# A gated cross-attention and expert block: the first group's chain reordered, group keys one step later, eight buffers for returned rows

### What is the reference?

```python
q, k, v = split_heads(layernorm(x) @ Wq + bq), split_heads(ctx @ Wk + bk), split_heads(ctx @ Wv + bv)
idx = top_k(norm(q, axis=-1), 32)             # half of the positions, for each head
attn = softmax(q[idx] @ k[idx].T / sqrt(8))   # among the chosen positions only
full[idx] = attn @ v[idx]                     # zero elsewhere
x = x + tanh(g_xattn) * (full @ Wo + bo)
h = layernorm(x)
y = expert_shared(h) + sum(w[e] * expert_e(h) for e in top2(softmax(h @ wr.T + rb)))
x = x + tanh(g_ffn) * y
```

### What was edited?

The first group: its normalisation and the copy of its transposed rows go from ScalarE to VectorE; its keys are copied by ScalarE before its queries instead of after its values; a dummy Exp stands at ScalarE's start; the constants are built by VectorE earlier, and half of the batch-selection table by ScalarE; its selection mask is transposed after its first scores. Statistics of the second group move behind the first group's transposes. TensorE gets further dummy products (8, 16 and 8) between the first group's products. Every later group's key product and key copies come one step later. The rows that come back have eight buffers, four over the keys, two over `probT` and two over `vblk`, and all sixteen loads are issued ahead of the first store.

```diff
-STATS_AT, NORM_AT, KEYS_AT, ... = -16, -10, (-9, -8), ...
+STATS_AT, NORM_AT, KEYS_AT, ... = -16, -10, (-8, -7), ...
+KEYS_OWN, STATS_OWN, SELT_OWN, QMASK_OWN = {0: -9, 1: 1}, {1: -6}, {0: 0}, {0: 1}
+KEYS_COPY_OWN = {0: -9, 1: 2}
...
-        back = kquad[:]....rearrange("p (s k m d) -> p s k m d", s=NYB, k=2, m=NT)
+        back = [space.rearrange("p (s k m d) -> p s k m d", k=2, m=NT, d=D)[:, i]
+                for space, n in ((kquad..., 4), (probT..., 2), (vblk..., 2)) for i in range(n)]
...
+        def groups_at(t, at, own={}):
+            return [g for g in range(NG) if own.get(g, GB * g + at) == t]
...
-            for u in range(NYB):
+            for u in range(NG):
                 load_back(u)
             for u in range(NG):
                 store(u)
-                if u + NYB < NG:
-                    load_back(u + NYB)
...
+            def first_use():              # ScalarE, ahead of its steps
+                act.wait_ge(c_warm, 1)
+                act.activation(unused[:], ones[:, 0:1], ACT.Exp)
+            def first_picks():            # ScalarE, at XT_AT
+                act.wait_ge(c_quad, 1)
+                act.copy(quadpick[:, 0:NQUICK], picked[:, 0:NQUICK]...).then_inc(c_quick, 1)
...
-                if t == VALUE_AT:
-                    for half in range(2):
-                        keys(0, half)
                 for half in range(2):
-                    for g in groups_at(t, KEYS_AT[half]):
-                        if g >= 1:
-                            keys(g, half)
+                    for g in groups_at(t, KEYS_AT[half], KEYS_COPY_OWN):
+                        keys(g, half)
...
+            def norm_at_once():           # VectorE, at NORM_AT
+                dve.wait_ge(shift_ok, 1)
+                for m in range(NT):
+                    i = dve.tensor_scalar(xn[:, m], xg[:, 0, m], rstd[:, m:m + 1], shift[:, m:m + 1], ALU.mult,
+                                          ALU.add)
+                i.then_inc(xn_ok, 1)
+            def norm_copy_at_once():      # VectorE, at XT_AT
+                dve.wait_ge(xnT_ps, 1)
+                dve.tensor_copy(xnT[:], bank[5][:]).then_inc(xnT_ok, 1)
...
+            def keep_warm(n):             # TensorE
+                for _ in range(n):
+                    pe.matmul(bank[2][:, 0:P], ones[:], ones[:], start=True, stop=True)
...
+                if t == LENGTH_AT:
+                    keep_warm(16)
...
+                if t == HALF_AT[0]:
+                    keep_warm(8)
-                for g in groups_at(t, SELT_AT):
+                for g in groups_at(t, SELT_AT, SELT_OWN):
                     select_transpose(g)
-                for g in groups_at(t, KEYS_AT[0]):
+                for g in groups_at(t, KEYS_AT[0], KEYS_OWN):
                     key_matmul(g)
                     if g == 0:
                         value_matmul(g)
+                        keep_warm(8)
```

More of the change, by code:

```diff
@@ L30 @@
 NYR = 3
-NYB = 4
 VW = DK + 1
@@ L49 @@
 NWARM = 40
+NQUICK = 4
 NPT = 4
 assert U % 8 == 0 and U // 8 == 4
-STATS_AT, NORM_AT, KEYS_AT, XT_AT, QUERY_AT, VALUE_AT, LENGTH_AT = -16, -10, (-9, -8), -7, -6, -5, -5
+STATS_AT, NORM_AT, KEYS_AT, XT_AT, QUERY_AT, VALUE_AT, LENGTH_AT = -16, -10, (-8, -7), -7, -6, -5, -5
 TOP_AT, HALF_AT, CHOSEN_AT, SELT_AT, QMASK_AT, EXPAND_AT, BIAS_AT = -4, (-4, -3), -3, -2, -1, -3, -8
@@ L104, in gated_block @@
         picked = sb("picked", [P, GB, 4])
+        unused = sb("unused", [P, 1])
         quadmask = sb("quadmask", [P, 4])
@@ L229, in gated_block @@
         hg = sb("hg", [P, HS, T])
-        back = kquad[:].rearrange("p g j t -> p (g j t)").rearrange("p (s k m d) -> p s k m d", s=NYB, k=2, m=NT)
+        back = [space.rearrange("p (s k m d) -> p s k m d", k=2, m=NT, d=D)[:, i]
+                for space, n in ((kquad[:].rearrange("p g j t -> p (g j t)"), 4),
+                                 (probT[:].rearrange("p s t -> p (s t)"), 2),
+                                 (vblk[:].rearrange("p g n x v -> p (g n x v)")[:, 0:2 * 2 * NT * D], 2))
+                for i in range(n)]
         ysb = sb("ysb", [P, 2, T])
@@ L253, in gated_block @@
         put = [sem(f"put{k}") for k in range(NYR)]
-        back_in = [sem(f"back_in{k}") for k in range(NYB)]
+        back_in = [sem(f"back_in{u}") for u in range(NG)]
         c_ident = sem("c_ident")
@@ L261, in gated_block @@
         c_quad = sem("c_quad")
+        c_quick = sem("c_quick")
         c_route = sem("c_route")
@@ L361, in gated_block @@
         TAB = 18
-        def groups_at(t, at):
-            g, off = divmod(t - at, GB)
-            return [g] if off == 0 and 0 <= g < NG else []
+        def groups_at(t, at, own={}):
+            return [g for g in range(NG) if own.get(g, GB * g + at) == t]
         def router_at(t, at, last_at):
@@ L424, in load_back @@
             def load_back(u):
-                if u >= NYB:
-                    sp.wait_ge(all_ok, u - NYB + 1)
                 for k in range(2):
-                    sp.dma_start(back[:, u % NYB, k],
+                    sp.dma_start(back[u][:, k],
                                  yscr[k * N + u * GT:k * N + (u + 1) * GT, :].rearrange("(p m) d -> p m d", m=NT)
-                                 ).then_inc(back_in[u % NYB], 16)
+                                 ).then_inc(back_in[u], 16)
             def clear(k):
@@ L595, in chosen @@
                 if g >= 1:
-                    gp.wait_ge(selT_ps, g)
-                gp.tensor_scalar(seld[:], src.unsqueeze(1).broadcast_to([P, 2, L]), 0.0, None,
-                                 ALU.is_lt).then_inc(seld_ok, 1)
+                    kept_queries(g)
                 gp.wait_ge(bias_ok, g + 1)
@@ L603, in chosen, with kept_queries @@
                                  quadmask[:].unsqueeze(2).broadcast_to([P, 4, L]), ALU.mult).then_inc(mask_ok, 1)
+                if g == 0:
+                    kept_queries(g)
+            def kept_queries(g):
+                if g >= 1:
+                    gp.wait_ge(selT_ps, g)
+                gp.tensor_scalar(seld[:], rest[:, 3].unsqueeze(1).broadcast_to([P, 2, L]), 0.0, None,
+                                 ALU.is_lt).then_inc(seld_ok, 1)
             def weights_lo(e):
@@ L642, in add_all @@
                 gp.wait_ge(fin_ok, u + 1)
-                gp.tensor_tensor(fin[:, u], fin[:, u], back[:, u % NYB, 0], ALU.add).then_inc(all_ok, 1)
+                gp.tensor_tensor(fin[:, u], fin[:, u], back[u][:, 0], ALU.add).then_inc(all_ok, 1)
             sum_mask()
@@ L652, in _ @@
                     chosen(g)
-                for g in groups_at(t, STATS_AT):
+                for g in groups_at(t, STATS_AT, STATS_OWN):
                     inverse_deviation(g)
@@ L661, in _ @@
                         add_bias(g)
-                if t == EXPAND_AT + 1:
+                if t == 0:
                     route_masks()
@@ L685, in _ @@
             act.dma_start(wr_sb[:, 0:E], wrT).then_inc(wr_in, 16)
+            def first_use():
[3 more added lines that the diff above has]
+                act.wait_ge(c_quad, 1)
+                act.copy(quadpick[:, 0:NQUICK], picked[:, 0:NQUICK].unsqueeze(3)
+                         .broadcast_to([P, NQUICK, 4, L])).then_inc(c_quick, 1)
             def weights_hi(e):
@@ L812, in slot @@
                     y_copy(i - 1)
+            first_use()
             for t in range(FIRST, LAST + 1):
@@ L827, in _ @@
                 for g in groups_at(t, XT_AT):
-                    norm_copy(g)
+                    if g >= 1:
+                        norm_copy(g)
                 for g in groups_at(t, QUERY_AT):
@@ L835, in _ @@
                     value_copy(g)
-                if t == VALUE_AT:
-                    for half in range(2):
-                        keys(0, half)
                 for half in range(2):
-                    for g in groups_at(t, KEYS_AT[half]):
-                        if g >= 1:
-                            keys(g, half)
+                    for g in groups_at(t, KEYS_AT[half], KEYS_COPY_OWN):
+                        keys(g, half)
+                if t == XT_AT:
+                    first_picks()
                 for hv in range(2):
@@ L846, in _ @@
                 for g in groups_at(t, NORM_AT):
-                    first_norm(g)
+                    if g >= 1:
+                        first_norm(g)
                 for g in router_at(t, PICK_AT, LAST_PICK_AT):
@@ L896, in masks @@
                                   ALU.add).then_inc(c_quad, 1)
-                dve.wait_ge(c_quad, 2)
-                dve.tensor_copy(quadpick[:], picked[:].unsqueeze(3).broadcast_to([P, GB, 4, L])).then_inc(c_quad, 1)
             def once():
+                dve.wait_ge(c_quad, 1)
+                dve.tensor_copy(quadpick[:, NQUICK:], picked[:, NQUICK:].unsqueeze(3)
+                                .broadcast_to([P, GB - NQUICK, 4, L])).then_inc(c_quad, 1)
                 dve.wait_ge(row_got, 16)
@@ L1132, in add_back @@
             def add_back(u):
```

(24 more changed lines are left out.)

### Where does the old version spend its time?

One profiled execution on the slowest core, in us unless ns is written; L12 is line 12 of the kernel. 1 busy time (PEld: TensorE's weight loads), 2 busy tenths in 40 slices (PEclk: granted clock), 3 DMA queues, 4 the chain that ended last, 5 costly groups with the idle time before them and its releaser, 6 DMA issues.

```text
span 491.8 us, 9852 instructions
## 1 busy us (share of the span) xinstructions
PE 446.8 (91%) x3161; PEld 315.6 (64%) x3161; DVE 389.9 (79%) x1139; ACT 267.1 (54%) x504; POOL 268.2 (55%) x361
## 2 busy tenths in 40 slices
PE   5599989898998999998879899999999999999950
PEld 4378767677776767676555667667666676666720
DVE  7488888999999889997867778787787777876661
ACT  2779787878888797656423333334333343333310
POOL 5665273678776858866454004454544545546353
PEclk9599999999999999999989999999999999999985
DMA  7059995313131311211014606556465564631294
GB/s 208 1 185 390 400 406 195 102 47 130 63 88 38 100 71 36 77 33 47 18 39 136 216 1 222 164 202 202 168 220 169 200 209 160 222 108 38 86 321 133
DMA packets 33379, 71.93 MB, mean 146 GB/s; under 512 B 5168, under 2 KB 16688, under 8 KB 33328
## 3 DMA queue, kind: packets, MB, share of 16 engines
q1 hardware_dynamic: 27744, 60.69, 35.7%
q0 software_dynamic: 4864, 10.27, 6.3%
q10 hardware_dynamic: 720, 0.34, 0.4%
HBM read 38.16 MB, written 33.11 MB: 145 GB/s over the span
## 4 chain that ended last, share of the span: by engine, by line
PE 51%; DVE 17%; issue 16%; POOL 10%; ACT 3%; DMA 1%; POOLq 0%; ACTq 0%; DVEq 0%
PE bank L1384 15%; PE bank L1399 9%; POOL yscr L636 8%; PE bank L1265 7%; PE bank L1289 4%; DVE mx L940 3%; PE bank L1276 3%; PE bank L1202 2%; PE bank L1267 2%; PE bank L1360 2%; PE bank L1412 1%; POOL x L643 1%; DVE prob L944 1%; PE bank L1221 1%; PE bank L1321 1%
## 5 line engine op out<-in xcount | busy, mean ns | idle before, releaser
L636 POOL DMA_INDIRECT yscr<-yrow,goes x88 | 84.2, 957 | 113.1 <-DVE yrow L1128 93.0
L1384 PE MATMUL bank<-jhi,wbuf 128*128 128x512 f32 (+1 forms) x264 | 106.1, 442 | 1.4 <-DVE hg L1115 1.4
L1109 DVE SCALAR_TENSOR_TENSOR tg<-tg,bank 128x512 f32<-128x512 f32 (+1 forms) x90 | 61.0, 678 | 45.2 <-ACT tg L797 45.2
L797 ACT ACTIVATE tg<-bank 128x512 f32<-128x512 f32 (+1 forms) x90 | 53.7, 596 | 49.6 <-PE bank L1384 43.8
L1265 PE MATMUL bank<-kquad,qexp 128*128 128x256 f32 x256 | 75.0, 389 | 0.7 <-DVE prob L944 0.7
L628 POOL DMA_INDIRECT xscr<-xrow,rows_to x64 | 63.4, 990 | 21.3 <-issue 15.3
L1115 DVE TENSOR_TENSOR hg<-tg,bank 128x512 f32<-128x512 f32 (+1 forms) x90 | 61.7, 686 | 3.1
L803 ACT COPY ysb<-bank 128x512 f32<-128x512 f32 x30 | 17.6, 586 | 81.9 <-PE bank L1399 81.9
L1399 PE MATMUL bank<-hg,wdbuf 128*128 128x512 f32 x132 | 60.3, 592 | 0.0
L1384 PEld LDWEIGHTS bank<-jhi,wbuf 128*128 128x128 f32 (+1 forms) x264 | 47.4, 180 | 17.4 <-issue 5.3
L1265 PEld LDWEIGHTS bank<-kquad,qexp 128*128 128x128 f32 x256 | 41.3, 195 | 24.7 <-issue 16.6
(11 more groups left out here) (198 smaller groups left out, 823.4 us busy)
## 6 DMA issues: line engine op xcount, KB each, us to landing
wbuf<-wscr SPq DMA_DIRECT2D x22, 704.0 KB, 4.1
xscr<-xrow SPq DMA_DIRECT2D x28, 548.0 KB, 7.9
xbuf<-xscr SPq DMA_DIRECT2D x22, 274.0 KB, 3.7
wscr<-wbuf SPq DMA_DIRECT2D x7, 704.0 KB, 4.0
wdbuf<-in_wd SPq DMA_DIRECT2D x22, 192.0 KB, 4.3
kquad<-yscr SPq DMA_DIRECT2D x16, 256.0 KB, 3.8
raw<-in_wraw SPq DMA_DIRECT2D x8, 352.0 KB, 6.6
xg<-in_x SPq DMA_DIRECT2D x8, 256.0 KB, 6.1
```

What stands on the lines that cost most here:

```text
L636: gp.indirect_dma_start(out=yscr, out_offset=bass.IndirectOffsetOnAxis(ap=goes[:, j, k:k + 1].bitcast(U32), axis=0), in_=yrow[:, j % NYR, ...
L797: act.activation(tg[0:w, n % 2], bank[n % 2][0:w, :], ACT.Tanh, scale=0.5).then_inc(t_ok, 1)
L1109: dve.scalar_tensor_tensor(ag[0:w, n % 2], tg[0:w, n % 2], 1.0, bank[n % 2][0:w, :], ALU.add, ALU.mult).then_inc(a_ok, 1)
L1384: last = pe.matmul(bank[bk_][0:w, :], wt[:, off + o:off + o + w], xx[:, i % NXS], start=k == 0, stop=k == 2)
```

### What were the times without the change?

| what | value |
|---|---|
| median of three runs | 495.78 us (495.26 to 495.79) |
| profiled execution, its own time | 493.53 us |
| its span in the profile | 491.8 us |
| TensorE busy (PE) | 446.8 us, 91% |
| VectorE busy (DVE) | 389.9 us, 79% |
| ScalarE busy (ACT) | 267.1 us, 54% |
| GpSimd busy (POOL) | 268.2 us, 55% |
| TensorE busy and granted clock, 0 to 12 us | 7.07 us, 1.00 |
| the same, 12 to 24 us | 6.95 us, 0.51 |
| the same, 24 to 36 us | 12.00 us, 0.92 |
| the same, 48 to 90 us | 40.42 us, 1.00 |
| the same, 160 to 300 us | 128.81 us, 0.99 |
| the same, 472 to 492 us | 2.02 us, 0.61 |
| softmax shift of a batch on VectorE (L940, L944), mean of each | 675 ns, 691 ns |

### What did the forecast say?

Three places were taken to count: the first group's chain, TensorE's waits in attention, and loads, adds and stores taking turns at the end. 6 + 2 + 4 = 12 us, cut to 11 for middle waits: 484.8 us, between 481.0 and 489.5 us.

### Faster or slower?

Change in run time: -0.37%.

The changed kernel takes 493.09 us (median of 20 runs, 491.36 to 496.03) against 495.08 us of the kernel before in the same runs (493.48 to 496.71). The ratio is 0.9963 with a 95% interval of 0.9945 to 0.9981: 0.4% faster, 2.0 us, where 11 us were forecast. The profiled execution took 491.54 us with a span of 489.8 us, also 2.0 us less than the span before.

What follows compares the result with a forecast made beforehand.

Steps and rivals of the forecast that it cites:

- 6 us at the start: First 24 us: shortening the first group's chain, which nothing overlaps, brings the first scores 6 us sooner.
- 2 us inside attention: Attention steps: TensorE's key products no longer wait for the selection mask VectorE copies in the same step; about 2 us back.
- 4 us at the end: Last 28 us: with all loads queued at once the adds follow one another and the last starts 4 us sooner.
- 1 us that waits of the middle would take: Between start and end: some of the start's gain is lost in waits, so 11 us is forecast instead of 12.
- have slack enough: Attention steps: statistics, keys and queries can bear the change of steps, so about 2 us come back.
- The term for table load, copies and normalisation: Start: 1.28 us table load and 2.78 us key copies off the chain, 0.8 us saved on normalisation; about 4.9 us.
- put it, with the clock, at 1 us: Start: mask transpose and second group's key product leave the stretch before the first scores, dummy products hold the clock; 1 us.
- the dummy products would hold the clock up: Start, TensorE: dummy products keep the clock up; counted within the 1 us more put on the start.
- the loads' round trips: End: loads five to eight wait for a buffer and a round trip, delaying the last adds; removing this gives 4 us.
- the loads queued ahead of the stores: End, rival: sixteen loads ahead of stores in one queue, plus a halved clock as attention begins; 497 us, slower 0.04.

### Why was the prediction wrong?

It had the sign and not the size: 11 us forecast, 2.0 us measured. The forecast was made of 6 us at the start, 2 us inside attention and 4 us at the end, less 1 us that waits of the middle would take. In the traces the changed kernel was 3.6 us ahead at the first scores, lost 2.8 us in one wait, won 1.1 us over the rest of attention and 0.24 us behind it, which makes about the 2.0 us. The largest shortfall is thus the end, some 3.8 us; the start was 2.4 us short, and the one wait took 1.8 us more than the whole allowance.

**Main cause of the small gain: most of the lead of the start was lost to the place of the second group's key copies.** The prediction said that statistics, keys and queries "have slack enough". That step failed. The key copies are ScalarE's copies of a group's keys out of TensorE's bank. For the second group they came not one step later but two to three, behind its queries on ScalarE (27.87 us, 2.77 us long), and TensorE, which next needs their bank for the length products of the queries, stood for 2.73 us. At the scores of batch 3 TensorE led the kernel before by 3.45 us, at those of batch 4 by 0.66 us. Three kernels without this wait, or with at most 0.7 us of it, bear it out. With three of the four copies left out (its scores then read only part of the keys) the kernel took 491.34 us, ratio 0.9903 to the kernel before; with the router's tables built at their old steps as well, 490.84 us, ratio 0.9900; and with all work done, but the copies at the steps of every other group, 491.03 us, ratio 0.9909. Their intervals end at 0.9941 or below. Those of the four kernels with the wait, of which the change has 0.9963, all begin at 0.9944 or above. From the first softmax to that of batch 8 the three took 21.36 to 22.87 us, the four 24.41 to 26.32 us. The ratios of the change and of the kernel with the copies in order differ by 0.0054, about 2.7 us. That is not quite the price of this place alone: the same edit put the second group's key product a step earlier and the first group's mask transpose back ahead of the first scores. And the traced execution of that kernel ended no sooner than the change's (spans of 489.9 and 489.8 us), so for the end of the kernel the gain stands on the times.

The routing masks and constants, tables that GpSimd and VectorE build once for the router, hid the lead on VectorE a batch earlier: its lead at the softmax fell from 4.56 us at batch 2 to 0.65 us at batch 3, since VectorE built them until 30.5 us. I first took both for causes that end together. With these tables alone at their old steps the ratio was 0.9972, no better than the change; on top of the one key copy they brought 0.3 us between batch 0 and batch 8. The delay they cause on VectorE is caught up by batch 8.

**The start: 6 us forecast, 3.6 us measured at the first scores.** The term for table load, copies and normalisation was 4.9 us: 1.28 us of table load, 2.78 us of key copies and 0.8 us saved on the normalisation. The normalisation was put at 0.8 us on VectorE and took 2.85 us, with single operations between 326 and 2,275 ns (the longest took 2,265 to 2,275 ns in all seven traces of the changed kernel and its variants); it ended at 10.83 us, later than ScalarE's 10.43 us before, so the table load's 1.28 us brought nothing either. GpSimd cleared two large buffers at that time:

```profile
7.37 1.80 POOL L525 MEMSET kquad<- 128x2048 f32 x1
9.12 1.06 POOL L526 MEMSET vblk<- 128x1152 f32 x1
```

The first two of the four operations filled the time from 7.98 to 10.32 us, and GpSimd's second clearing ended at 10.18 us; the last two took 0.51 us together. No run moved the clearing, so this is read from the trace alone. The Trainium skill, "SBUF — State Buffer", section "Who interferes with whom", says that VectorE's two-port modes and GpSimd take a shared pair of ports as an exclusive lock, and that `tensor_scalar` can run in such a mode; these rows agree.

Of the key copies' 2.78 us only 1.5 us could be had. These are rows of the kernel before, the transposes of the values and their spreading behind the key copies:

```profile
15.91 1.12 PE L1242 MATMUL bank<-ident,vT 128*128 128x128 f32 x4 [1.02 <-ACT vT L741]
...
18.55 0.87 ACT L754 ACTIVATE vblk<-bank,halfmask 128x256 f32<-128x256 f32 x2
```

The transposes ended at 17.03 us, 1.5 us ahead of the spreading. In the changed kernel the values were copied at 16.29 us, but their transposes began only at 16.93 us, behind sixteen of the new dummy products. So the first spread values came just 0.5 us sooner (18.03 for 18.55 us). The other 3.1 us of the 3.6 us are the order: mask transpose, mask copy and the second group's key product no longer stood ahead of the first scores. The prediction named this and put it, with the clock, at 1 us. By the first softmax the lead was 4.7 us, since at a granted clock of 1.00, where the kernel before had 0.50, each pair of its score products took 0.60 us for 1.06 us. The second group's key product of 1.10 us then still had to be done, ahead of batch 2. That the dummy products would hold the clock up was not so in this execution, with 0.50 from 14 to 18 us. It was 1.00 there in three of the six variants' traces, and in these the first scores began at 18.70 to 18.85 us.

**The keys a step later: 2 us forecast, 1.1 us seen in the trace and not settled.** The key products' waits for the selection mask vanished as forecast. But the mask's transpose then waited for GpSimd instead, 5.0 us over the run against 2.8 us before. I had counted the wait that goes and not looked for the one behind it.

**The end: 4 us forecast, 0.1 to 0.25 us measured.** The step that failed was to hold the loads' round trips for the bound. VectorE does three adds among the last jobs and the other five only after the last shared group's finish (473.00 us in the changed kernel). From there GpSimd adds five groups without a stop, 7.86 us; before, it took 476.17 to 484.25 us, 8.08 us, with one gap of 0.63 us. Only that gap was to be had, and part of it went into slower adds. With four buffers put back the last add ended 20.43 us after the first load instead of 20.18 us; the times of that kernel, 491.75 to 500.07 us, are too far apart to show so little. From the last add to the end of the span both the kernel before and the changed one took about 7.5 us, so the loads queued ahead of the stores cost nothing there.

### What carries over to other kernels?

A chain that is shortened at the start is worth what is still there some batches later: follow the lead over the kernel before through a marker that both have (here VectorE's first softmax operation), and look at the interval in which it falls. Take a marker on each engine that may be held: here VectorE's lead fell at batch 3 for one reason and TensorE's at batch 4 for another, and it was the second that lasted. When an operation is moved behind others on an in-order engine, price the wait of whoever needs its buffer next, not only of whoever needs its result. Before counting loads' round trips as the bound of an end, find the engine that works without a stop there, and from which event on.

### What did the runs show of the hardware?

A quiet stretch of TensorE cost more than its length in some executions. After the 2.73 us wait the granted clock stayed at 1.00 in two traces (the change, and the change with four buffers), and was at 0.50 (1.2 GHz) from 32 to 34 us in two others with the same wait (the router's tables at their old steps, and the later groups' keys at their old steps), where pairs of products took 1.06 us for 0.60 us. From batch 3 to batch 5 TensorE's lead over the kernel before fell by 2.79 us in each of the first two and by 4.48 us in each of the other two: the lower clock cost some 1.7 us more. In the first two the clock had been 0.50 from 14 to 18 us and 1.00 from 20 us on; in the other two it had been 1.00 up to the wait.

The three kernels without that wait showed no such fall between 28 and 40 us, and none of their 12 runs (four each) took over 492.61 us, while 5 of the change's 20 took over 495 us at a mean clock of 0.964. What made these five slow stays open: the two traced executions whose clock fell after the wait took 492.47 and 493.49 us, at mean clocks of 0.977 and 0.983.

The Trainium skill, "TensorE: Matmul & The Clock Gate", section "What's actually happening", says that the gate follows how busy TensorE has lately been and that the point of change varies from run to run; the traces agree, with 0.50 and 1.00 after equal waits.
